# A small attention with tiled scores, a transposed context and roots for four batches, and id rows spread by DMA

## The chip, the cores and the metric

The kernel runs on one core of one Trainium2 chip. The metric is the device time of one execution in microseconds (us), the median of several. Engines: PE is TensorE (PEld its weight loads), DVE VectorE, ACT ScalarE, POOL GpSimd, SP SyncE. SBUF and PSUM are the on-chip memories; PSUM has eight banks, called A[0], A[1], B[0], B[1], C[0], C[1], D and E here.

## The reference

A language-model tower on 64 batches of 128 tokens and 128 channels, in float32:

```python
h = tok(x, token_table, pos_table, row_table, col_table, ...)   # embedding and layer norm
h = h + L0_attn(norm(h), ...)     # 8 heads of 128 channels
h = h + L0_ffn(norm(h), ...)      # 6 experts, mixed per batch
h = h + L1_attn(norm(h), ...)     # state space along the tokens
h = h + L1_ffn(norm(h), ...)
```

The two parts that the change touches:

```python
# tok: ids of token, row and column of each token
rc = concatenate([row_table[row_ids], col_table[col_ids]], -1)
x = token_table[ids] + pos_table[:T] + einsum('btd,ed->bte', rc, w_spatial) * mask
x = (x - mu) * rsqrt(var + LN_EPS) * ln_gamma + ln_beta

# L1_ffn: small attention (8 heads of 16 channels), then 8 experts
h = _layernorm(x, ln1_g, ln1_b)
q, k, v = ((h @ w + b).reshape(B, S, 8, 16) for w, b in ((wq, bq), (wk, bk), (wv, bv)))
attn = softmax(einsum('bqhd,bkhd->bhqk', q, k) / sqrt(16), -1)
x = x + einsum('bhqk,bkhd->bqhd', attn, v).reshape(B, S, D) @ wo + bo
h2 = _layernorm(x, ln2_g, ln2_b)
probs = softmax(h2 @ router_w + router_b, -1)     # the two best of 8 experts per token
...
return x + moe_out
```

The caller normalises ahead of L1_ffn, and L1_ffn normalises again; the kernel takes both norms from one set of statistics, as two roots.

## The kernel before

The program has phases, entered by all engines together. In each, every engine runs its own instruction stream, a function of a step number j, and the streams meet at semaphores. `wait(engine, semaphore, n)` stops an engine until the semaphore has n. The order on each engine is written out by hand: in step j the operations belong to different batches (j + 4, j + 3, …, j − 7), as `on(j + k)` says, so that one batch goes through the stages over several steps. `run_steps` unrolls the first and last steps and loops over four steps (two in the first attention) between.

- **First attention** (52 to 690 us, function `step`): embedding, norm, projections, scores, softmax and output for batch after batch. The token's three ids are to be compared with 96 keys on 96 partitions: the id rows lie on three partitions (`idrow`, in SBUF buffer `wide`, loaded by one DMA, L477), one matmul per batch (L1524, with the constant `spread`) copies each to 32 partitions of bank D, and VectorE compares (L1044, `onehot`). The one-hot rows times the table give the embedding.
- **Experts, state space** (692 to 1240 us): untouched.
- **Small attention** (1240 to 1656 us, functions `attend`). GpSimd takes the two roots of each batch from VectorE's statistics (L643 to L648), builds half of the masked keys `km` (L653), adds the constant of the context to `named` (L660), adds the attention's result to H (L664) and takes the second norm's root (L537, L539, L669). VectorE normalises (L1229 to `n2`, L1231 to `named`), takes statistics (L1023, L1025), each score row's maximum (L1221, with its scaling L1224), half of the masked keys (L1243), logits (L1250), `x2` (L1257), and the context over its row sums (L1265, L1268). ScalarE does the exponentials (L1419), copies transposed probabilities (L1427), keys, queries and values (L1434 to L1436), the second norm (L1442, L1443) and the transposed rows (L1458). TensorE multiplies: queries, keys, values (L1702 to L1704), scores (L1710), output and logits (L1716, L1718), transposes (L1725), context (L1731) and transposes of probabilities (L1739). The scores of eight heads are one product of queries with keys masked per head: 128 queries by 8 × 128 keys, in C[0] and C[1]. The row sums come from a column of ones beside the values.
- **Routing, scatter, expert tiles** (1656 to 1974 us). VectorE routes (from L773); 64 indirect DMAs scatter the rows, and a loop over 71 tiles computes the experts.

The waits ahead of the scores on TensorE:

```python
for h, ready in enumerate((d_km0, d_km1)):
    wait(pe, ready, j + 1)
    wait(pe, d_exp, 2 * j + h - 1)
    pe.matmul(C[h][:], qT[:, par % 2], half(km, h), start=True, stop=True).then_inc(d_s, 1)
```

Each bank is written again as soon as its own exponentials of the batch before are done.

## Time and profile before

| | us |
|---|---|
| median of 3 runs | 1976.01 |
| lowest, highest | 1974.94, 1979.14 |
| the profiled execution | 1976.2 |
| its span on the core | 1974.4 |

| engine | busy us | share of the span |
|---|---|---|
| PE | 1706.4 | 86% |
| DVE | 1340.9 | 68% |
| ACT | 1186.6 | 60% |
| POOL | 1025.4 | 52% |

The span is the time from the first to the last instruction in the trace; the profiled execution's time has 1.8 us around it. Busy time is summed over the whole program, whose phases have different limits, so the views of single stretches say more. In a view of groups each row has a line, an engine, an operation, the buffers written and read, the count, then busy time and mean length, then the idle time of the engine just before these instructions and what ended it. Buffer names are wide: `arena`, `small`, `wide` and `big` hold many things, so the line tells what it is.

### The profile page before, as it was taken

The numbers are of one execution on the slowest core, as the hardware profiler recorded it, in microseconds if no ns is written. First come the engines' busy times: TensorE is split into PE (matmuls) and PEld (weight loads), VectorE is DVE, ScalarE is ACT, GpSimd is POOL, SyncE is SP. The second block draws the span as 40 slices with busy tenths as digits, with TensorE's granted clock in tenths as the row PEclk, the third lists the DMA queues.
The fourth block names the chain that finished last, engine by engine and source line by source line (L and its number), as shares of the span: only waits on it lengthen the run. The fifth ranks groups of instructions, "written<-read, shape, count | busy, mean of one in ns | idle before, by whom it ended". The sixth has DMA issues, their size and how long they took to land.

```text
span 1974.4 us, 43647 instructions
## 1 busy us (share of the span) xinstructions
PE 1706.4 (86%) x10679; PEld 1421.0 (72%) x10680; DVE 1340.9 (68%) x3793; ACT 1186.6 (60%) x3430; POOL 1025.4 (52%) x1789
## 2 busy tenths in 40 slices
PE   3999999999999949999999968799999994208887
PEld 2899999999999837777777746477778773207776
DVE  6777777777777686777777756688887775204443
ACT  0666666666666626777777742488888883104554
POOL 2455555555555324444444430477777772574555
PEclk7999999999999959999999979799999996558999
DMA  3000000000000090000000000000000003103330
GB/s 136 1 0 0 0 0 0 0 0 0 0 0 0 2 162 1 1 0 0 0 0 0 0 6 0 1 12 11 11 11 11 11 11 96 34 30 48 48 47 17
DMA packets 53554, 34.85 MB, mean 18 GB/s; under 512 B 10403, under 2 KB 49471, under 8 KB 53367
## 3 DMA queue, kind: packets, MB, share of 16 engines
q1 hardware_dynamic: 41226, 27.99, 6.2%
q0 software_dynamic: 12272, 6.22, 2.4%
q8 instruction: 22, 0.36, 0.1%
q14 instruction: 34, 0.28, 0.0%
HBM read 19.00 MB, written 17.86 MB: 19 GB/s over the span
## 4 chain that ended last, share of the span: by engine, by line
PE 48%; issue 12%; DVE 11%; POOLq 10%; DVEq 7%; POOL 5%; ACT 4%; DMA 1%; ACTq 1%; SPq 1%
PE bank L292 19%; PE bank L1532 6%; PE bank L1556 6%; PE bank L1519 6%; PE bank L1564 3%; ACT bank L1361 3%; DVE parts L1121 3%; POOL sorted_x L678 2%; POOLq L538 2%; POOLq L647 2%; DVEq L1284 2%; POOLq L668 1%; POOLq L645 1%; DVEq L1289 1%; PE bank L1524 1%
## 5 line engine op out<-in xcount | busy, mean ns | idle before, releaser
L292 PE MATMUL bank<-parts 128*128 128x512 f32 x2304 | 596.6, 404 | 15.6 <-DVE parts L1121 4.0
L292 PEld LDWEIGHTS bank<-parts 128*128 128x128 f32 x2304 | 416.4, 190 | 140.8 <-DVE parts L1121 61.1
L613 POOL TENSOR_TENSOR parts<-arena,parts 128x512 fp32r<-128x512 f32 x128 | 164.7, 1287 | 223.7 <-ACT parts L1354 223.7
L1361 ACT ACTIVATE bank<-bank,vecT 128x512 f32<-128x512 f32 x256 | 169.5, 662 | 109.0 <-PE bank L292 106.8
L1322 ACT ACTIVATE arena<-bank,small 128x128 f32<-128x128 f32 x512 | 179.8, 377 | 81.3 <-DVE small L1040 81.3
L1329 ACT ACTIVATE arena<-bank 128x512 f32<-128x512 f32 x128 | 76.5, 597 | 152.1 <-PE bank L292 147.2
L1419 ACT ACTIVATE arena<-bank,small 128x128 f32<-128x128 f32 x512 | 146.0, 368 | 26.1 <-issue 18.3
L690 POOL DMA_INDIRECT out<-arena x71 | 110.1, 1551 | 83.1 <-DVE arena L1300 79.7
L1132 DVE TENSOR_TENSOR bank<-bank,arena 128x512 f32<-128x512 f32 x128 | 89.3, 697 | 83.8 <-ACT bank L1361 83.7
L1485 ACT ACTIVATE arena<-bank,arena 128x128 f32<-128x128 f32 x284 | 81.0, 369 | 84.9 <-PE bank L1776 84.9
L1532 PE MATMUL bank<-arena 128*128 128x128 f32 x1024 | 130.8, 281 | 0.9 <-ACT arena L1315 0.9
L537 POOL TENSOR_SCALAR small<-small 128x1 f32<-128x1 f32 x192 | 43.0, 224 | 166.9 <-DVE small L1025 161.7
L539 POOL TENSOR_TENSOR small<-small,neg_half 128x1 f32<-128x1 f32 x192 | 112.8, 587 | 29.4 <-issue 17.2
L1710 PE MATMUL bank<-arena 128*128 128x512 f32 x256 | 125.1, 612 | 3.1 <-DVE arena L1243 2.3
L1556 PEld LDWEIGHTS bank<-arena 128*128 128x128 f32 x1024 | 124.2, 192 | 4.9
L1532 PEld LDWEIGHTS bank<-arena 128*128 128x128 f32 x1024 | 119.2, 192 | 9.5 <-issue 1.1
L1519 PE MATMUL bank<-arena 128*128 128x128 f32 x1024 | 124.8, 275 | 0.0
L1556 PE MATMUL bank<-arena 128*128 128x128 f32 x1024 | 124.6, 275 | 0.0
L1731 PEld LDWEIGHTS bank<-arena 128*128 128x128 f32 x1024 | 119.4, 192 | 1.6 <-issue 1.3
L1731 PE MATMUL bank<-arena 128*128 128x17 f32 x1024 | 119.0, 259 | 0.8 <-ACT arena L1427 0.8
L1519 PEld LDWEIGHTS bank<-arena 128*128 128x128 f32 x1024 | 119.4, 192 | 0.0
L1322 ACT ACTIVATION_READ_ACCUMULATOR arena<-bank,small 128x1 f32 x512 | 111.0, 217 | 0.0
(341 smaller groups left out, 3883.2 us busy)
## 6 DMA issues: line engine op xcount, KB each, us to landing
sorted_x<-empty SPq DMA_DIRECT2D x1, 4579.5 KB, 39.0
arena<-sorted_x SPq DMA_DIRECT2D x71, 64.5 KB, 1.8
out<-big SPq DMA_DIRECT2D x16, 256.0 KB, 2.3
big<-in_L_ffn_w SPq DMA_DIRECT2D x1, 2048.0 KB, 9.3
con<-in_constants SPq DMA_DIRECT2D x1, 1731.5 KB, 8.8
out<-arena POOLq DMA_INDIRECT x71
sorted_x<-wide,arena POOLq DMA_INDIRECT x64, 2.3
arena<-in_L_ffn_W SPq DMA_DIRECT2D x1, 1023.0 KB
```

Source lines behind the costliest of these rows:

```text
L292: last = eng.matmul(dst, lhs[a], rhs[b], start=start and k == 0, stop=stop and k == 2)
L539: return pool.tensor_tensor(out, ve, neg_half[:], ALU.pow)
L613: pool.tensor_tensor(hid_lo[:, c % 4], hid[:, (c // 2) % 2], hid_hi[:, c % 4].bitcast(F32), ALU.subtract).then_inc(lo_even, 1)
L690: pool.indirect_dma_start(out.rearrange("b t d -> (b t) d"), bass.IndirectOffsetOnAxis(ap=tile_token[:, n:n + 1], axis=0), tile_y[:, n, :] ...
L1322: last = act.activation(prob[:, c, :], C[h][:, k * P:k * P + P], ACT.Exp, bias=negm[:, c:c + 1], scale=SCALE, accum_out=rsum[:, c:c + 1])
L1361: act.activation(ring[c % 4][:], ring[c % 4][:], ACT.Gelu, bias=fb1[:, c:c + 1]).then_inc(gelu_done, 1)
L1419: last = act.activation(prob2[:, par % 2, c, :], C[h][:, k * P:k * P + P], ACT.Exp, bias=negm[:, c:c + 1], scale=DK ** -0.5)
L1519: last = pe.matmul(C[h][:, k * P:k * P + P], wq[:, c, :], gws[:, c, :], start=True, stop=True)
L1532: last = pe.matmul(E[:, 0:P], pts[:, c, :], us[:, (par + 1) % 2, c, :], start=c == 0, stop=c == HEADS - 1)
L1556: last = pe.matmul(A[h][:, k * P:k * P + P], wv[:, c, :], xws[:, c, :], start=True, stop=True)
L1710: pe.matmul(C[h][:], qT[:, par % 2], half(km, h), start=True, stop=True).then_inc(d_s, 1)
L1731: last = pe.matmul(D[:, h * (DK + 1):(h + 1) * (DK + 1)], pts2[:, h, :], vals[:, (par - 2) % 4, h, :], start=True, stop=True)
```

## The change

**Id rows.** The constant `spread`, the matmul L1524 and its semaphore go. Instead SP issues six DMAs that copy each id row from memory to 32 partitions, three for the first eight batches (384 KB in all) and three for the others (2.75 MB). VectorE compares from SBUF. The next matmul of the step, which waited for the comparison, waits for another semaphore of TensorE's own stage.

**Small attention.**
- *Scores*: four matmuls of 64 rows by 256 columns. Keys are masked per half of the channels, in one VectorE operation straight from PSUM with the bias; ScalarE's key copy and GpSimd's half of the mask go. All four wait for both groups of exponentials of the batch before.
- *Row sums*: the exponentials sum (`accum_out`); VectorE takes a reciprocal of each sum repeated over 16 columns, 128 columns in all; TensorE transposes it.
- *Context*: each head's values are 32 columns wide (one half zeros), so eight matmuls write four column tiles of 32 and leave the context transposed in D; VectorE multiplies by the transposed reciprocals.
- *Logits*: eight extra columns of the value product and of the output product, put together in the routing with seven more VectorE operations there.
- *Roots*: for four batches at once, in every fourth step on GpSimd, from statistics that VectorE takes seven batches ahead. `named` comes from `n2` in two GpSimd operations. The second norm's roots also come for four.
- *Start*: two more rounds between TensorE and VectorE, and three more steps in the ramp (from −7); the ramp at the end is one step shorter.

The order on VectorE in one step of the small attention; before, from the normalised rows (L1229) to the addition of the output (L1257, `x2`) and its statistics; names with `d_` are semaphores:

```order
L1229 TENSOR_SCALAR arena<-big,small 128x128 [waits d_t3,d_rs1]
L1231 TENSOR_SCALAR wide<-big,small 128x128
L1023 BN_STATS small<-big 128x6 [waits d_rs1]
L1025 BN_AGGR small<-small 128x2
L1221 TENSOR_REDUCE small<-bank4 128x4 [waits d_s]
L1224 TENSOR_SCALAR small<-small 128x4 [waits d_exp]
L1243 TENSOR_TENSOR arena<-arena,con 128x512 [waits d_qv,d_s]
L1221 TENSOR_REDUCE small<-bank5 128x4 [waits d_s]
L1224 TENSOR_SCALAR small<-small 128x4 [waits d_exp]
L1257 TENSOR_TENSOR arena<-bank7,wide 128x128 [waits d_based,d_wl]
L1023 BN_STATS small<-arena 128x6 [waits d_rs3]
```

and after, from the reciprocal (L1265) over the normalised rows (L1272), keys (L1277), logits' part (L1279), maxima (L1257) and addition (L1289) to the statistics:

```order
L1265 RECIPROCAL arena<-small 128x128 [waits d_t3,d_exp]
L1272 TENSOR_SCALAR arena<-big,small 128x128 [waits d_based,d_t3,d_rs1]
L1277 SCALAR_TENSOR_TENSOR arena<-bank1,vecT,con 128x512 [waits d_qkv,d_s]
L1279 COPY arena<-bank1 128x8
L1257 TENSOR_REDUCE small<-bank4 128x4 [waits d_s]
L1260 TENSOR_SCALAR small<-small 128x4 [waits d_exp]
L1257 TENSOR_REDUCE small<-bank5 128x4 [waits d_s]
L1260 TENSOR_SCALAR small<-small 128x4 [waits d_exp]
L1289 TENSOR_TENSOR wide<-wide,bank7 128x128 [waits d_based,d_wl]
L1290 COPY arena<-bank7 128x8
L1050 BN_STATS small<-wide 128x6
L1052 BN_AGGR small<-small 128x2
```

The keys have moved from between the maxima to ahead of both, and a reciprocal of 128 columns stands first. The statistics of the batch to come (L1023, L1025 ahead of the maxima before) now stand behind the last two rows shown, as a second pair.

The order on GpSimd in one step; before, the row of `named` (L660), H (L664), the second root (L537 to L669), the first roots (L643 to L648) and the keys (L653):

```order
L660 TENSOR_TENSOR wide<-wide,rowsP 128x128 [waits d_n2]
L664 TENSOR_TENSOR big<-big,arena 128x128 [waits d_x2]
L537 TENSOR_SCALAR small<-small 128x1 [waits d_mv3,d_n3]
L539 TENSOR_TENSOR small<-small,neg_half 128x1
L669 TENSOR_SCALAR small<-small 128x1
L643 TENSOR_SCALAR small<-small 128x1 [waits d_mv1,d_n2]
L644 TENSOR_SCALAR small<-small 128x1
L646 TENSOR_TENSOR small<-small,neg_half 128x2
L648 TENSOR_SCALAR small<-small 128x2
L653 TENSOR_TENSOR arena<-arena,con 128x512 [waits d_qv,d_s]
```

and after, in a step with the block of roots (L650 to L658), then `scaled` and `named` (L662, L664) and H (L668):

```order
L650 TENSOR_SCALAR small<-small 128x4 [waits d_mv1,d_n2]
L651 TENSOR_SCALAR small<-small 128x4
L653 TENSOR_TENSOR small<-small,neg_half 128x8
L655 TENSOR_TENSOR small<-small 128x4
L656 TENSOR_TENSOR small<-small 128x4
L658 TENSOR_TENSOR arena<-small 128x4
L662 TENSOR_TENSOR arena<-arena 128x128 [waits d_n2]
L664 TENSOR_TENSOR wide<-arena,rowsP 128x128
L668 TENSOR_TENSOR big<-big,wide 128x128 [waits d_x2]
```

The roots have become one block of six operations ahead of the row of `named`; in the three steps after it only the last three rows stand.

The diff, cut to its core:

```diff
@@ SP @@
-            sp.dma_start(idrow[0:3, :, :], ids_rows).then_inc(ids_placed, 16)
+            for first, last, placed in ((0, 8, ids_placed), (8, nb, ids_rest)):
+                for k in range(3):
+                    sp.dma_start(idrow[32 * k:32 * k + 32, first:last, :],
+                                 ids_rows[k, first:last, :].partition_broadcast(32)).then_inc(placed, 16)
...
@@ attend on GpSimd @@
+                if par == 0 and on(j + 4):
+                    b = at(j + 4, 4)
                     wait(pool, d_n2, j + 4, own=True)
-                    wait(pool, d_mv1, j + 5, own=True)
-                    pool.tensor_tensor(rs2x, va2, neg_half[:].broadcast_to([P, 2]), ALU.pow)
+                    wait(pool, d_mv1, j + 8, own=True)
+                    pool.tensor_scalar(va2[:, :, 0], mva[:, :, 1], LN_EPS, None, ALU.add)
+                    pool.tensor_scalar(va2[:, :, 1], mva[:, :, 1], 1 + LN_EPS, LN_EPS ** 2, ALU.mult, ALU.add)
+                    pool.drain()
+                    pool.tensor_tensor(rs2x, va2, neg_half[:].unsqueeze(2).broadcast_to([P, 4, 2]), ALU.pow)
+                    pool.drain()
+                    pool.tensor_tensor(mr2x, rs2x[:, :, 1], mva[:, :, 0], ALU.mult)
+                    pool.tensor_tensor(s12, rs2x[:, :, 0], rs2x[:, :, 1], ALU.mult)
+                    pool.drain().then_inc(d_rs1, 4)
+                    pool.tensor_tensor(ratio[:, b], s12, va2[:, :, 1], ALU.mult)
+                    pool.drain()
...
                 if on(j + 2):
+                    wait(pool, d_n2, j + 3, own=True)
+                    pool.tensor_tensor(scaled[:, par % 2], n2[:, par % 2], ratio[:, at(j + 2)].broadcast_to([P, P]), ALU.mult)
+                    pool.drain()
+                    pool.tensor_tensor(named[:, at(j + 2), 0:P], scaled[:, par % 2].unsqueeze(1), ctx_bias.unsqueeze(1), ALU.add).then_inc(d_based, 1)
...
+                if par == 2 and on(j - 3):
...
@@ attend on VectorE @@
+                if on(j - 1):
+                    wait(dve, d_exp, 2 * j)
+                    wait(dve, d_t3, j + 2)
+                    dve.reciprocal(rinv2[:, (par + 1) % 2].rearrange("p (h n) -> p h n", n=DK),
+                                   rsum2[:, (par + 1) % 2].unsqueeze(2).broadcast_to([P, HEADS, DK])).then_inc(d_rinv, 1)
                 if on(j + 3):
-                    wait(dve, d_rs1, j + 4)
+                    wait(dve, d_rs1, j + 7 - k)
+                    wait(dve, d_based, j + 2)
...
+                if on(j + 1):
+                    dve.scalar_tensor_tensor(km[:, (par + 1) % 2], A[1][:, P:2 * P].unsqueeze(1).broadcast_to([P, 4, P]), bk_col,
+                                             const("head_in_half").unsqueeze(2).broadcast_to([P, 4, P]), ALU.add, ALU.mult)
+                    dve.tensor_copy(direct[:, at(j + 1), :], A[1][:, 3 * P:3 * P + MOE_E].unsqueeze(1))
+                    dve.drain().then_inc(d_km, 1)
...
+                if on(j + 7):
+                    wait(dve, d_rs1, j + 7 - k, own=True)
+                    stats(sta[:, k], mva[:, k], H[:, at(j + 7), :]).then_inc(d_mv1, 1)
                 if on(j - 2):
+                    dve.tensor_tensor(ctxT[:, par % 2], D[:, 0:P], turned[:, 1, :], ALU.mult).then_inc(d_ctx, 1)
...
@@ attend on ScalarE @@
                         last = act.activation(prob2[:, par % 2, c, :], C[h][:, k * P:k * P + P], ACT.Exp, bias=negm[:, c:c + 1],
-                                              scale=DK ** -0.5)
+                                              scale=DK ** -0.5, accum_out=rsum2[:, par % 2, c:c + 1])
...
-                    act.activation(kT, A[1][:, P:2 * P], ACT.Identity, bias=bk_col)
+                    wait(act, d_km, j + 2)
                     act.activation(qT[:, (par + 1) % 2], A[1][:, 0:P], ACT.Identity, bias=bq_col)
+                    for o in range(2):
+                        act.activation(vals[:, (par + 1) % 4, o::2, o * DK:o * DK + DK],
+                                       A[1][:, 2 * P:3 * P].rearrange("p (h o n) -> p h o n", o=2, n=DK)[:, :, o, :], ACT.Copy)
...
@@ step on TensorE @@
-                if on(j + 5):
-                    wait(pe, oh_ready, j + 5)
-                    wait(pe, g_evac, upto(j + 1))
-                    pe.matmul(D[0:TABLE_ROWS, P:2 * P], const("spread", 3), idrow[0:3, at(j + 5), :],
-                              start=True, stop=True).then_inc(bc_done, 1)
...
@@ attend on TensorE @@
                 if on(j):
                     wait(pe, d_qv, j + 1)
+                    wait(pe, d_exp, 2 * j)
+                    for k in range(2):
+                        for h in range(2):
+                            m = slice(64 * h, 64 * h + 64)
+                            last = pe.matmul(C[h][:, 256 * k:256 * k + 256], qT[m, par % 2],
+                                             km[m, par % 2, 2 * k:2 * k + 2, :].rearrange("p h k -> p (h k)"), start=True, stop=True)
...
+                    for o in range(2):
+                        for t in range(4):
+                            last = pe.matmul(D[32 * t:32 * t + 32, 0:P], vals[:, (par - 2) % 4, 2 * t + o, :], pts2[:, 2 * t + o, :],
+                                             start=o == 0, stop=o == 1)
```

## Rows read from the trace of the kernel before

**Rows 1.** Windows: stretch, length, each engine's busy time (instructions), clock, DMA.
```profile
52.00:640.00 588.00, 587.07 (x4334) 542.17 (x4333) 462.47 (x1402) 368.00 (x1296) 296.86 (x754) 1.00 0.00 0
1320.00:1600.00 280.00, 274.88 (x1889) 221.42 (x1888) 222.95 (x691) 239.56 (x738) 219.13 (x461) 0.99 0.04 11
```

**Rows 2.** Chain of waits: start, length, engine, line; end of first attention.
```profile
632.38 1.79 PE bank L1519 x16
...
642.39 1.79 PE bank L1519 x16
...
651.83 1.79 PE bank L1519 x16
```

**Rows 3.** Chain of waits by line, 1460 to 1473 us, two attention steps.
```profile
by line: issue 21.9%; POOLq L538 15.9%; POOLq L668 14.1%; POOLq L647 11.7%; POOLq L645 11.0%; POOL big L664 9.5%; POOLq L649 5.5%; POOL small L537 5.1%; POOL small L644 2.9%; POOL arena L653 2.0%; POOLq L112 1.4%; POOL small L669 0.9%; POOL
```

**Rows 4.** Scores' line: instructions, shortest/median/longest ns, first and last start.
```profile
L1710 PE MATMUL bank<-arena x256: 592/593/1221, 1255.3 to 1635.0; 128*128 128x512 f32 x128
```

**Rows 5.** Timeline, first id spread: start, length, group [idle before, releaser].
```profile
33.51 0.71 PE L1524 MATMUL bank<-wide,con 3*96 3x128 f32 x2 [5.24 <-DMA wide<-ids_rows]
```

**Rows 6.** Timelines of ScalarE: first attention, small attention, its end.
```profile
303.99 0.37 ACT L1322 ACTIVATE arena<-bank,small 128x128 f32<-128x128 f32 x1 [1.31 <-DVE small L1040]
...
305.28 0.22 ACT L1322 ACTIVATION_READ_ACCUMULATOR arena<-bank,small 128x1 f32 x1
305.37 0.38 ACT L1322 ACTIVATE arena<-bank,small 128x128 f32<-128x128 f32 x1
...
1456.95 1.14 ACT L1419 ACTIVATE arena<-bank,small 128x128 f32<-128x128 f32 x4 [0.17 <-issue]
...
1632.74 0.40 ACT L1458 ACTIVATE arena<-bank 128x256 f32<-128x256 f32 x1
```

**Rows 7.** Costliest groups: VectorE's reciprocals (busy us, mean ns, idle before).
```profile
L1265 DVE RECIPROCAL small<-bank 128x8 f32<-128x8 f32 x64 | 11.8, 184 | 3.0 <-PE bank L1731 3.0
...
L780 DVE RECIPROCAL arena<-arena 128x64 f32<-128x64 f32 x1 | 0.6, 553 | 0.1
```

**Rows 8.** Costliest groups: other VectorE operations of the small attention and L1006.
```profile
L1221 DVE TENSOR_REDUCE small<-bank 128x4 f32<-128x512 f32 x128 | 87.8, 686 | 8.5 <-PE bank L1710 8.2
...
L1025 DVE BATCH_NORM_AGGREGATE small<-small 128x2 f32<-128x6 f32 x320 | 58.3, 182 | 23.4
...
L1243 DVE TENSOR_TENSOR arena<-arena,con 128x512 f32<-128x512 f32 x64 | 44.1, 689 | 1.2 <-ACTq L1438 0.9
...
L1023 DVE BATCH_NORM_STATS2 small<-arena 128x6 f32<-128x128 f32 x128 | 37.7, 295 | 19.4 <-issue 17.7
...
L1229 DVE TENSOR_SCALAR arena<-big,small 128x128 f32 (+1 forms) x64 | 34.1, 533 | 13.5 <-POOLq L649 8.2 <-issue 5.2
...
L1224 DVE TENSOR_SCALAR small<-small 128x4 f32<-128x4 f32 x128 | 25.8, 201 | 13.5
...
L1257 DVE TENSOR_TENSOR arena<-bank,wide 128x128 f32<-128x128 f32 x64 | 18.6, 291 | 8.8 <-issue 2.9 <-ACTq L1444 0.4
...
L1006 DVE SCALAR_TENSOR_TENSOR arena<-big,bank 128x512 f32<-128x512 f32 x6 | 5.6, 1036 | 1.9 <-DMA big<-in_L_attn_bv 1.5 <-PE bank L1498 0.4
```

**Rows 9.** Costliest groups: GpSimd's.
```profile
L643 POOL TENSOR_SCALAR small<-small 128x1 f32<-128x1 f32 x64 | 32.6, 510 | 18.5 <-DVE small L1025 11.3 <-issue 3.8
...
L660 POOL TENSOR_TENSOR wide<-wide,rowsP 128x128 f32 (+1 forms) x64 | 27.8, 434 | 0.2 <-issue 0.2
...
L626 POOL TENSOR_TENSOR rstd<-rstd,neg_half 128x64 f32<-128x64 f32 x1 | 10.6, 10565 | 0.1
```

**Rows 10.** Timeline of GpSimd: pow over two elements.
```profile
1456.89 0.73 POOL L646 TENSOR_TENSOR small<-small,neg_half 128x2 f32<-128x2 f32 x1 [0.16 <-issue]
```

**Rows 11.** Timelines: a round ahead of the small attention, start of the routing.
```profile
1242.80 0.49 PE L1695 MATMUL bank<-arena 128*128 128x128 f32 x2 [1.39 <-DVEq L1212]
...
1656.39 0.69 DVE L775 TENSOR_TENSOR arena<-arena 128x512 f32<-128x512 f32 x1
```

**Rows 12.** Windows: a stretch at the end of the small attention.
```profile
1648.00:1652.00 4.00, 2.23 (x8) 1.64 (x8) 1.10 (x5) 1.28 (x5) 2.17 (x6) 0.50 0.16 46
```

More of the change, by code:

```diff
@@ L74, in constants @@
     parts["key"] = key
-    spread = np.zeros((P, TABLE_ROWS))
-    for r in range(3):
-        spread[r, 32 * r:32 * r + 32] = 1.0
-    parts["spread"] = spread
     pick = np.zeros((P, FFN_E))
@@ new lines, in attend @@
+                if on(j - 3):
+                    k = (par + 1) % 4
+                    wait(dve, d_wl, j - 2)
+                    wait(dve, d_based, j - 2)
+                    row = named[:, at(j - 3), 0:P]
+                    dve.tensor_tensor(row, row, E[:, 0:P].unsqueeze(1), ALU.add)
+                    dve.tensor_copy(logits[:, at(j - 3), :], E[:, P:P + MOE_E].unsqueeze(1))
+                    dve.drain().then_inc(d_x2, 1)
+                    wait(dve, d_rs3, j - 3 - k, own=True)
+                    stats(stc[:, k], mvc[:, k], named[:, at(j - 3), 0:P]).then_inc(d_mv3, 1)
@@ L1703, in attend @@
                     pe.matmul(A[1][:, P:2 * P], ak, turned[:, 0, :], start=True, stop=True)
[L1704 removed]
+                    pe.matmul(A[1][:, 2 * P:3 * P + MOE_E], turned[:, 0, :], av_router, start=True, stop=True).then_inc(d_qkv, 1)
                 if on(j):
                     wait(pe, d_qv, j + 1)
[L1707 to L1710 removed]
```

238 lines of the change are left out of this document (111 added, 127 removed).

## The prediction

> **What bounds the kernel now.** I read the busy time of the engines by stretch first [rows 1]. In the first attention TensorE is busy 587.07 of 588 us at granted clock 1.00: this stretch is worth what its matmuls take. In the small attention no engine stands out so: TensorE 274.88 of 280, ScalarE 239.56, VectorE 222.95, GpSimd 219.13. Full occupancy is not proof there, so I read the chain of waits. In the first attention it runs through TensorE, and the starts of one line of scores give the period [rows 2]: 632.38 to 642.39 is 10.01 us, and 642.39 to 651.83, a step in which the embedding goes on but no id row is spread, is 9.44. The spread matmul is 0.57 us of each step, though its group shows less busy time, because it stands between other work on TensorE. For the small attention the chain of two steps consists of GpSimd alone and its issue time [rows 3]: GpSimd's busy time hides the sixth of a microsecond after each drain. The step there is the span of the score matmuls over their count [rows 4]: 128 score pairs in 64 steps from 1255.3 to 1635.0 us, so (1635.0 − 1255.3)/63 = 6.02 us.
>
> **First attention.** The change takes the spread matmul away, so 59 steps (j = 0 to 58) fall from 10.01 to 9.44: 59 × 0.57 = 34 us; the ramp of five steps ahead of it, each with one spread, gives 2 more. That needs VectorE to follow in 9.44: it was busy 462.47/588 × 10.01 = 7.9 us per step [rows 1], so it does, and the comparison that it now makes from SBUF is not longer than from PSUM. What replaces the matmuls is six DMAs on SP's queue. The first id rows reached the first spread 5.24 us after TensorE went idle [rows 5]; the new first three, for eight batches, go at the same point, ahead of what is behind them. The rest (2.75 MB) is wanted three steps in, some 45 us later, so I cost it at nothing; if it came late, it would be one wait of a few microseconds, not one per step. What stands behind it on SP's queue is needed in the next phase only. First attention: −36, between −39 and −33.
>
> **Small attention, one plain step.** GpSimd loses its mask product and three of four pow calls and is not the bound any more. What then closes the loop? In the new VectorE order the reciprocal waits for the second group of exponentials, and behind it stand the normalised rows, the masked keys and the first row maximum; the first group of exponentials waits for that maximum, and the score matmuls wait for both groups, since both banks are now written together. So the step is ScalarE's two groups and then VectorE's row, one after the other; before, one bank's maxima ran beside the other bank's exponentials.
> - ScalarE: exponentials now also sum. In the first attention a group of four such starts at 303.99, its last sum ends at 305.28 + 0.22 = 305.50, and what follows starts at 305.37, 0.13 before that; four without sums take 1.14 [rows 6]. First group 1.38 to the next start, the copy of 256 columns 0.40 less 0.13 of overlap, second group 1.51, and two semaphores, estimated at 0.05 each: 3.3.
> - VectorE from there: a reciprocal over 128 columns. The rows have 8 columns at 184 ns and 64 at 553 [rows 7], a slope of 6.6 ns, so 0.98; bounds 0.9 and 1.1. Normalised rows 0.53; masked keys between 0.69 (the product it replaces) and 1.04 (the same operation from PSUM, strided); I take 0.75, since that strided row's cost lies in its stride; a small copy 0.20; maximum 0.69; its scaling 0.20 [rows 8]. Sum 3.35, less a little where neighbours run into one another: 3.2, between 2.9 and 3.6.
> - Together 6.5 us, bounds 6.2 and 6.95. The score matmuls (four of half depth; 1.9 us if they run one by one, as two of 0.6 us in two passes do now [rows 4]) lie beside VectorE's first 2.2 us, and ScalarE's query and value work lies there too.
>
> The Trainium skill ("VectorE: DVE Perf Modes", section Walkthrough, First, the fixed hardware budget) says that a reciprocal is an iterative divide with a repeat count of 8, and gives VectorE 0.96 GHz in its Specifications. That would be an estimate of 128 × 8 cycles, 1.07 us; the trace's 553 ns for 64 agrees, and the sum would move by 0.1 us a step, 6 us in all.
>
> **Every fourth step.** The roots of four batches are now taken in one block, and the block waits for the statistics of the last of them, which VectorE makes late in the same step: after its first scaling come maximum 0.69, scaling 0.20, addition 0.29, copy 0.20 and two statistics of 0.29 + 0.18 [rows 8], with drains 2.7 us. Then GpSimd: two scalings of 0.2 to 0.5, pow, two products. Pow costs 10565 ns for 64 elements and 0.73 for 2, so 0.16 per element and 1.7 for 8 [rows 9, 10]; each drain costs about 0.16 more [rows 10]. Roots at 3.3 after the statistics, then ratio, scaled row and named row, 0.2 + 0.43 + 0.43 and drains [rows 9]: 4.85. VectorE's normalised rows of the next step wait for the roots and for the named row that stands behind the block on GpSimd's queue. Without that wait they would start at 3.3 + 1.0 = 4.3 after the scaling; now 2.7 + 4.85 = 7.5. The stall is 3.2 us (2.5 to 3.8), with the keys, the maxima, ScalarE and TensorE behind it. It comes 15 times (j = 1, 5, … 57). The block of the second roots is taken two steps ahead of its use, so it costs nothing as long as GpSimd has idle time, which it has.
>
> **Edges.** Two more rounds between TensorE and VectorE before the loop, each a matmul of 0.49 [rows 11], up to three small VectorE operations of 0.2 to 0.3 [rows 8] and drains: +2.7. Seven more operations on 512 columns ahead of the routing, 0.69 each with drains between some [rows 11]: +5. The tail is shorter by a routed batch or so, since logits come with the context's product: −2.
>
> **Sum.** 63 × (6.5 − 6.02) = +30; 15 × 3.2 = +48; edges +6; first attention −36: +48 on the profiled 1976.2, which equals the median 1976.01. Forecast **2024**; its own range 1992 to 2065 (plain step −19 to +28, stall ±10, the rest ±3).
>
> **Rivals.**
> 1. *Faster: the loop doesn't close in series.* If the exponentials of the next pair overlap VectorE's row, VectorE's own occupancy is the bound: adding its rows (1.0, 0.53, 0.75, 0.2, two times 0.69 + 0.2, 0.29, 0.2, two times 0.47, product 0.29) gives 5.9, about 5.8 with overlap. Then 63 × −0.22 − 36 + 6 = −44: **1932**. For it speaks that the engines have slack; against it the waits named above. It decides when the mean step falls below 6.50: −36 + 6 + 63x = 0 at x = 0.48.
> 2. *The stall doesn't come.* GpSimd starts the block so early, or the statistics come so early, that the roots are there. Plain 6.5 only: +30 + 6 − 36 = 0: **1976**, either side. The order of VectorE's statistics behind both maxima speaks against it.
> 3. *TensorE is late.* It was busy 274.88 of 280, 5.9 us of each 6.02 [rows 1]; a transpose less and logits joined to a product make about 5.6. Four times a step the array changes between whole and tiles. From 0.23 us for each change (5.6 + 4 × 0.23 = 6.5) TensorE sets the plain step. At a lone matmul's 0.49 [rows 11] it needs 7.6; the forecast's mean step is 6.5 + 15 × 3.2/63 = 7.26, so that adds 63 × 0.3 = 19 us if the stalls hide behind it and 63 × 1.1 = 69 if they add; I take 31: **2055**. Or the clock falls: the nearest row is 2.23 us busy of 4 at clock 0.50 [rows 12]. At half the clock 5.6 us become 11; six such steps, one in ten, are 34 us, the same size.
> 4. *The change does not do what it says:* tiles run one after another. Then TensorE is as before and, since it isn't on the chain, 2024 stays.
>
> The Trainium skill ("TensorEngine Tiling (Array Packing)", section Key Properties) says that tiles work independently and that a change of tiling mode drains TensorE. No row of this trace has a tile; the first half would empty TensorE further, which rival 3 prices by the clock, the second half is rival 3's other price.
>
> **Chances.** Forecast 0.58, rival 1 0.13, rival 2 0.11, rival 3 0.17, anything else 0.01. The range reaches to rival 3's upper end and below rival 2's middle: 1962 to 2070 leaves out rival 1 and the ends. A difference of 0.2%, 4 us, is about what a measurement can tell from none. Rival 1 and half of rival 2 are faster: 0.17; 0.04 same; 0.79 slower.
>
> **What would show it.** In the changed kernel's trace: the first attention's period 9.44; the span of the score matmuls near 63 × 7.3 = 460 us; starts of scores 6.5 apart three times and 9.7 the fourth, with VectorE idle ahead of its normalised rows and released by GpSimd's named row; reciprocal near 1.0 us; pow over 8 near 1.7. The forecast is wrong if the fourth gap is missing (rival 2), if exponentials start while VectorE is still in its first row (rival 1), or if VectorE waits for scores (rival 3).

## The result and the profile after

The changed kernel takes 2030.64 us (median of 4 runs, 2029.83 to 2031.37) against 1976.94 of the kernel before: 1.0271 times as long, 95% interval 1.0254 to 1.0289. Its profiled execution took 2029.83 us with a span of 2028.0, 53.6 more than before. The forecast was 2024, the range 1962 to 2070.

Three views place the 53.6 us. First the chain of waits of the changed kernel in the first attention (start, length, engine and line; L1546 is the line of scores that was L1519):

```profile
575.98 1.79 PE bank L1546 x16
...
604.30 1.79 PE bank L1546 x16
...
641.34 1.79 PE bank L1546 x16
```

Three steps take 604.30 − 575.98 = 28.32, so 9.44 each instead of the 10.01 of [rows 2]. The last such row stands at 641.34; in the kernel before it stood at 679.43, so −38.1 us:

```profile
679.43 1.79 PE bank L1519 x16
```

Then the scores' line of the small attention, as in [rows 4]:

```profile
L1740 PE MATMUL bank<-arena x512: 376/416/792, 1221.0 to 1689.2; 64*128 64x256 f32 x171
```

and the windows of the two attentions, as in [rows 1] (busy time of TensorE, its weight loads, VectorE, ScalarE and GpSimd, then TensorE's granted clock):

```profile
52.00:640.00 588.00, 587.77 (x4481) 556.23 (x4480) 485.47 (x1481) 391.94 (x1376) 309.66 (x794) 1.00 0.00 0
1300.00:1600.00 300.00, 195.76 (x1653) 141.64 (x1651) 204.45 (x590) 202.28 (x905) 96.19 (x238) 0.87 0.03 9
```

The first scores stand at 1221.0, 34.3 us earlier than before, so the start of the small attention lost 3.8 of the 38.1. From there 468.2 us go to the last scores instead of 379.7: 7.43 a step instead of 6.03, +88.5. TensorE, 98% busy before, is busy 195.76 of 300 us, its granted clock is 0.87, and the busiest engine, VectorE, has 204.45. Nothing is full, so something waits. What is left, from the last scores to the end, gives −0.6. The sum: −38.1 + 3.8 + 88.5 − 0.6 = 53.6.

What waits is seen on VectorE. These are rows of its timeline over a little more than four steps (start, length, line, operation, then idle time before and what ended it); L1265 is the reciprocal, L1272 the normalised rows, L1257 a maximum:

```profile
1439.53 0.55 DVE L1272 TENSOR_SCALAR arena<-big,small 128x128 f32 x1 [3.78 <-POOL wide L664]
...
1445.27 0.95 DVE L1265 RECIPROCAL arena<-small 128x128 f32<-128x128 f32 x1 [0.41 <-ACT arena L1454]
...
1447.67 0.69 DVE L1257 TENSOR_REDUCE small<-bank 128x4 f32<-128x512 f32 x1 [0.55 <-PE bank L1740]
...
1451.92 0.95 DVE L1265 RECIPROCAL arena<-small 128x128 f32<-128x128 f32 x1 [0.39 <-ACT arena L1454]
...
1458.89 0.95 DVE L1265 RECIPROCAL arena<-small 128x128 f32<-128x128 f32 x1 [1.06 <-ACT arena L1454]
...
1465.19 0.95 DVE L1265 RECIPROCAL arena<-small 128x128 f32<-128x128 f32 x1 [0.18 <-ACT arena L1454]
...
1475.67 0.95 DVE L1265 RECIPROCAL arena<-small 128x128 f32<-128x128 f32 x1 [0.41 <-ACT arena L1454]
```

The reciprocals start 6.65, 6.97, 6.30 and 10.48 us apart, and this repeats in the loop: 30.40 for four steps. The long one holds some 3.8 us (3.78 in the first row, which belongs to the round before) in which VectorE stands before its normalised rows and is released by GpSimd's named row (L664), as forecast. GpSimd's own rows show the block between (L650 the first scaling, L653 pow, L664 the named row):

```profile
1464.94 0.23 POOL L650 TENSOR_SCALAR small<-small 128x4 f32<-128x4 f32 x1 [7.91 <-DVE small L1052]
...
1465.58 1.66 POOL L653 TENSOR_TENSOR small<-small,neg_half 128x8 f32<-128x8 f32 x1 [0.15 <-issue]
...
1469.22 0.46 POOL L664 TENSOR_TENSOR wide<-arena,rowsP 128x128 f32 x1 [0.25 <-issue]
```

The block starts when the statistics come and its named row ends 4.74 us later.

The 6.30 step shows the plain loop. ScalarE's first exponentials wait for the scaling of VectorE's first maximum (L1260), and the reciprocal at 1465.19 in the rows above waits for ScalarE's last ones (L1454):

```profile
1461.77 0.17 DVE L1260 TENSOR_SCALAR small<-small 128x4 f32<-128x4 f32 x1
...
1461.98 0.37 ACT L1454 ACTIVATE arena<-bank,small 128x128 f32<-128x128 f32 x1 [0.57 <-DVE small L1260]
```

In the 6.65 step the delay is TensorE's. Its scores in that step and the next (eight records each), and three windows around them:

```profile
1445.56 2.08 PE L1740 MATMUL bank<-arena 64*128 64x256 f32 x8
...
1451.94 1.13 PE L1740 MATMUL bank<-arena 64*128 64x256 f32 x8 [0.39 <-ACT arena L1454]
```

```profile
1440.00:1444.00 4.00, 0.02 (x1) 0.05 (x1) 3.27 (x11) 2.54 (x14) 0.85 (x4) 0.76 0.00 0
1444.00:1448.00 4.00, 4.00 (x16) 2.93 (x17) 2.94 (x9) 3.19 (x14) 0.84 (x3) 0.50 0.00 0
1452.00:1456.00 4.00, 2.80 (x33) 1.99 (x34) 3.54 (x9) 2.36 (x9) 2.05 (x7) 1.00 0.19 55
```

TensorE had 0.02 us of work in the four microseconds ahead; then its granted clock is 0.50, the lower of its two levels (1.2 GHz), and the scores take 2.08 instead of 1.13. The maximum at 1447.67 waited 0.55 for them. In the 6.97 step the delay is ScalarE's, ahead of the second norm (L1489):

```profile
1453.41 0.49 ACT L1489 ACTIVATE wide<-wide,small  x1 [1.52 <-POOLq L680]
```

It stood 1.52 us until GpSimd had the second roots (L680), and its later work moved back: the next reciprocal, at 1458.89, waited 1.06 us for it.

### The profile page after: what moved, and what is told of

It is laid out like the page before. It is cut to its first block, busy times and chain, and to the rows that moved or that the text cites. A ratio compares the mean times of both kernels' runs of the same rounds, so it can differ in the third digit from the quotient of the medians.

```text
span 2028.0 us, 43026 instructions
## 1 busy us (share of the span) xinstructions
PE 1603.9 (79%) x10623; PEld 1323.5 (65%) x10624; DVE 1357.0 (67%) x3805; ACT 1182.4 (58%) x3874; POOL 874.8 (43%) x1533
## 4 chain that ended last, share of the span: by engine, by line
PE 47%; DVE 14%; issue 12%; DVEq 8%; ACT 7%; POOLq 4%; POOL 4%; ACTq 1%; DMA 1%; SPq 1%
PE bank L287 18%; PE bank L1554 6%; PE bank L1578 6%; PE bank L1546 6%; ACT arena L1454 3%; PE bank L1586 3%; POOL sorted_x L691 3%; ACT bank L1394 2%; DVE parts L1148 2%; DVE small L1257 2%; PE bank L1740 2%; DVEq L1317 2%; POOLq L654 1%; DVEq L1280 1%; DVEq L1322 1%
## 5 line engine op out<-in xcount | busy, mean ns | idle before, releaser
L1355 ACT ACTIVATE arena<-bank,small 128x128 f32<-128x128 f32 x512 | 180.3, 378 | 81.0 <-DVE small L1067 81.0
L1454 ACT ACTIVATE arena<-bank,small 128x128 f32<-128x128 f32 x512 | 182.6, 382 | 34.5 <-DVE small L1260 31.5
L1731 PE MATMUL bank<-arena 128*128 128x128 f32 x128 | 34.6, 358 | 123.4 <-ACT arena L1481 123.3
L1578 PEld LDWEIGHTS bank<-arena 128*128 128x128 f32 x1024 | 124.1, 191 | 4.9
L1554 PE MATMUL bank<-arena 128*128 128x128 f32 x1024 | 124.9, 275 | 0.9 <-ACT arena L1348 0.9
L1546 PE MATMUL bank<-arena 128*128 128x128 f32 x1024 | 124.8, 275 | 0.0
L1578 PE MATMUL bank<-arena 128*128 128x128 f32 x1024 | 124.5, 275 | 0.0
L1554 PEld LDWEIGHTS bank<-arena 128*128 128x128 f32 x1024 | 119.5, 192 | 1.1 <-issue 1.1
L1546 PEld LDWEIGHTS bank<-arena 128*128 128x128 f32 x1024 | 119.4, 192 | 0.0
L1454 ACT ACTIVATION_READ_ACCUMULATOR arena<-bank,small 128x1 f32 x512 | 113.0, 221 | 0.0
L1731 PEld LDWEIGHTS bank<-arena 128*128 128x128 f32 x128 | 22.5, 221 | 136.2 <-issue 120.4
L1355 ACT ACTIVATION_READ_ACCUMULATOR arena<-bank,small 128x1 f32 x512 | 110.9, 217 | 0.0
L1740 PE MATMUL bank<-arena 64*128 64x256 f32 x512 | 91.8, 487 | 22.3 <-ACT arena L1454 22.2
L1064 DVE TENSOR_REDUCE small<-bank 128x4 f32<-128x512 f32 x128 | 88.5, 691 | 30.7 <-PE bank L1546 30.7
```

What stands on the lines that cost most here:

```text
L1064: dve.tensor_reduce(mx[:, m], heads4(C[h]), X, ALU.max)
L1355: last = act.activation(prob[:, c, :], C[h][:, k * P:k * P + P], ACT.Exp, bias=negm[:, c:c + 1], scale=SCALE, accum_out=rsum[:, c:c + 1])
L1454: last = act.activation(prob2[:, par % 2, c, :], C[h][:, k * P:k * P + P], ACT.Exp, bias=negm[:, c:c + 1], scale=DK ** -0.5, accum_out=rsu ...
L1546: last = pe.matmul(C[h][:, k * P:k * P + P], wq[:, c, :], gws[:, c, :], start=True, stop=True)
L1554: last = pe.matmul(E[:, 0:P], pts[:, c, :], us[:, (par + 1) % 2, c, :], start=c == 0, stop=c == HEADS - 1)
L1578: last = pe.matmul(A[h][:, k * P:k * P + P], wv[:, c, :], xws[:, c, :], start=True, stop=True)
```

## The experiments

Each kernel ran beside the kernel before on the same chip; the ratios are to that.

**The id rows alone.** The kernel before with the first part of the change only:

```diff
-            sp.dma_start(idrow[0:3, :, :], ids_rows).then_inc(ids_placed, 16)
+            for first, last, placed in ((0, 8, ids_placed), (8, nb, ids_rest)):
+                for k in range(3):
+                    sp.dma_start(idrow[32 * k:32 * k + 32, first:last, :],
+                                 ids_rows[k, first:last, :].partition_broadcast(32)).then_inc(placed, 16)
...
-                    pe.matmul(D[0:TABLE_ROWS, P:2 * P], const("spread", 3), idrow[0:3, at(j + 5), :],
-                              start=True, stop=True).then_inc(bc_done, 1)
```

> The kernel before with the id rows alone changed: spread by six DMAs, no spread matmul; the small attention is untouched. Theory (the two parts add): each step of the first attention falls from 10.01 to 9.44 us, 36 to 38 us in all, so about 1939 us against 1976 to 1977; the first attention's period in the trace is 9.44. Rival A (VectorE or the 2.75 MB copy takes the matmul's place): the period stays near 10 or a wait of some us stands in the fourth step; 1950 to 1977. Rival B (the gain in the changed kernel came from elsewhere): no change.

Measured: 1938.34 us, ratio 0.9814 (0.9798 to 0.9831). The chain of waits has the same period (L1525 is the line behind the scores there):

```profile
604.47 1.79 PE bank L1525 x16
...
613.91 1.79 PE bank L1525 x16
```

That is 9.44. The id rows alone give −38, as in the changed kernel, so the rest of the change costs 2030.6 − 1938.3 = +92; the profile above has 3.8 + 88.5 − 0.6 = 91.7 for it.

**First statistics a step earlier.** The changed kernel with

```diff
-                if on(j + 7):
-                    k = (par + 3) % 4
-                    wait(dve, d_rs1, j + 7 - k, own=True)
-                    stats(sta[:, k], mva[:, k], H[:, at(j + 7), :]).then_inc(d_mv1, 1)
+                if on(j + 8):
+                    k = par
+                    wait(dve, d_rs1, j + 8 - k, own=True)
+                    stats(sta[:, k], mva[:, k], H[:, at(j + 8), :]).then_inc(d_mv1, 1)
```

> The changed kernel with VectorE's first statistics taken one step earlier (eight batches ahead, one more ramp step), so that the block of four roots can start before the step in which its results are wanted; the same operations. Theory (the 10.48 us step is the chain statistics, roots, ratio, scaled, named, then normalised rows): the four steps 10.48, 6.65, 6.97, 6.30 become about 6.3, 6.3, 7.0, 6.3, so 15 x 4.5 = 67 us less: about 1963 us. Rival A (VectorE's statistics now wait for the block instead): about half of the stall comes back, 1990 to 2000. Rival B (TensorE at its lower clock or the tiles set the long step): 2025 to 2031.

Measured: 1966.96 us, ratio 0.9949 (0.9932 to 0.9965); 63.7 us less than the changed kernel. The steps are 6.30, 6.30, 6.97, 6.30: the 10.48 is gone, and with it the 6.65: the granted clock from 1300 to 1600 us is 0.96 instead of 0.87. The chain of the stall is shown; that the 6.65 came from the lower clock behind the stall agrees with it.

**Second norm a step later.**

```diff
-                if on(j - 6):
-                    k = (par + 2) % 4
-                    wait(act, d_hadd, j - 5)
-                    wait(act, d_rs3, j - 2 - k)
+                if on(j - 7):
+                    k = (par + 1) % 4
+                    wait(act, d_hadd, j - 6)
+                    wait(act, d_rs3, j - 3 - k)
```

> The changed kernel with the second norm's application (ScalarE, in place on the named row) one step later, so that ScalarE doesn't wait for the block of the second roots in the step in which that is made. Theory: the 6.97 us step, in which ScalarE stood 1.52 us ahead of its norm, becomes 6.3: 15 x 0.67 = 10 us less, about 2020 us. Rival A: the block on GpSimd now starts later and holds up the named row of the next steps: no gain or a few us slower, 2030 to 2040. Rival B (the 6.97 comes from somewhere else): 2031, with a step of 6.97 left.

Measured: 2020.4 us, ratio 1.0224 (1.0207 to 1.0242): 10.2 us less than the changed kernel. The 6.97 step is 6.38, and the 10.48 and 6.65 are still there.

**Both.**

> The changed kernel with both moves, first statistics a step earlier and second norm a step later. Theory: every step of the small attention 6.3 us, the length of the chain ScalarE's two groups and VectorE's row from reciprocal to first maximum; 2031 - 67 - 10 = about 1954 us, clock near 1 in the loop. Rival A (one of the moves makes the other wait): 1965 to 2000. Rival B (without stalls the loop overlaps and VectorE's own 5.7 us set the step): 63 x 0.6 less still, about 1916 us.

Measured: 1961.95 us, ratio 0.9927 (0.9910 to 0.9943): 68.7 us less than the changed kernel, not 77. Three steps of four are 6.30 and the fourth 6.38, as with the later norm alone. The two gains together are 5 us short of their sum, and the steps account for little of it: from the first scores to the last the later norm saves 7.5 us here (406.4 to 398.9) and 8.3 in the changed kernel (468.2 to 459.9). Why the rest is missing outside the steps isn't shown. The scores' line, with (1620.6 − 1221.7)/63 = 6.33 a step:

```profile
L1740 PE MATMUL bank<-arena x512: 376/376/792, 1221.7 to 1620.6; 64*128 64x256 f32 x171
```

So without the stalls the changed attention is still 0.3 us a step slower than the old one. If the prediction is right, this remainder is the loop in series; the next runs test that.

**The reciprocal twice**, in the changed kernel:

```diff
+                    dve.reciprocal(spare.rearrange("p (h n) -> p h n", n=DK),
+                                   rsum2[:, (par + 1) % 2].unsqueeze(2).broadcast_to([P, HEADS, DK]))
```

> The changed kernel with the reciprocal over 128 columns taken twice (once into a spare buffer). If VectorE's row from the reciprocal to the first maximum closes the loop in series with ScalarE's two groups, each of the three plain steps of four grows by the reciprocal's 0.87 to 0.95 us, and the step with the stall doesn't (VectorE stands 3.8 us there, behind the reciprocal): 48 x 0.9 = 43 us more, about 2074 us. Rival A (the loop overlaps, VectorE only 5.7 us busy of 6.3): 48 x 0.3 = 14 us more, 2045. Rival B (the stalls too grow, so the reciprocal stands ahead of what they wait for): 63 x 0.9 = 57, 2087.

Measured: 2053.08 us, +22.4, half of what the theory expected. The first of the two reciprocals in each step:

```profile
1404.99 0.95 DVE L1266 RECIPROCAL arena<-small 128x128 f32<-128x128 f32 x1 [0.47 <-ACT arena L1457]
...
1412.09 0.95 DVE L1266 RECIPROCAL arena<-small 128x128 f32<-128x128 f32 x1 [0.17 <-ACT arena L1457]
...
1422.55 0.95 DVE L1266 RECIPROCAL arena<-small 128x128 f32<-128x128 f32 x1 [0.40 <-ACT arena L1457]
...
1429.65 0.95 DVE L1266 RECIPROCAL arena<-small 128x128 f32<-128x128 f32 x1 [0.39 <-ACT arena L1457]
...
1436.84 0.95 DVE L1266 RECIPROCAL arena<-small 128x128 f32<-128x128 f32 x1 [0.47 <-ACT arena L1457]
```

Steps of 7.10, 10.46, 7.10 and 7.19: the long step grows by nothing, and the three short ones are now nearly equal. The 6.30 grew by 0.80, the 6.65 and 6.97 only by 0.45 and 0.22. Their delays were beside VectorE's row, not added to it, so they hide the second reciprocal in part. To separate this, the same in the version without stalls:

**The reciprocal twice, with both moves.**

> The version with both moves (even steps of 6.30 to 6.38 us, 1961.95 us), with the reciprocal over 128 columns taken twice. In the changed kernel this cost 22 us, not 43, since two of its three short steps held delays on other engines beside which the second reciprocal lay. Theory (ScalarE's groups and VectorE's row are in series): here nothing hides it, each step grows by 0.81, the pitch of two reciprocals: 63 x 0.81 = 51 us less what the two steps of 6.38 already hold, about 2010 us, steps of 7.1. Rival (the loop overlaps, and only VectorE's occupancy counts, 5.0 us busy of 6.3): at most 63 x 0.3 = 19 us, 1981 or below.

Measured: 2010.1 us, ratio 1.0167 (1.0148 to 1.0185), +48 against 1961.95. Two starts:

```profile
1348.19 0.95 DVE L1266 RECIPROCAL arena<-small 128x128 f32<-128x128 f32 x1 [0.28 <-ACT arena L1457]
...
1355.30 0.95 DVE L1266 RECIPROCAL arena<-small 128x128 f32<-128x128 f32 x1 [0.38 <-ACT arena L1457]
```

That is 7.11 in three steps of four, and 7.19 in the fourth: 0.81 more than without. An operation more in VectorE's row costs its full pitch (the time from its start to the next one's) in every step, though VectorE, busy 248.60 us from 1300 to 1600, isn't full. The loop is in series.

**The tiles in another order**, in the changed kernel:

```diff
-                    for k in range(2):
-                        for h in range(2):
+                    for h in range(2):
+                        for k in range(2):
```

> The changed kernel with the four score matmuls in another order, so that the two of one half of the rows follow each other and the halves alternate no more. If tiles of different halves ran side by side (eight records in 1.13 us), the four now take up to 1.9 us. Theory: they lie beside VectorE's 2.2 us from reciprocal to keys, so plain steps stay 6.3; only the step after the stall, in which VectorE waited 0.55 us for scores at the lower clock, grows, at most 15 x 0.8 = 12 us: 2031 to 2043. Rival A (TensorE is on the chain): 63 x 0.75 more, 2075 or above. Rival B (the order doesn't matter to the array): 2031 and 1.13 us again.

Measured: 2030.58 us against 2030.64; the eight records take the same time:

```profile
1452.21 1.14 PE L1740 MATMUL bank<-arena 64*128 64x256 f32 x8 [0.39 <-ACT arena L1454]
```

That is rival B: the order of the tiles makes no difference to the time.

**Opening the loop.** On the version with both moves: each half of the scores waits for its own bank, both maxima come first on VectorE, and the keys follow ScalarE's values:

```diff
-                    wait(pe, d_exp, 2 * j)
-                    for k in range(2):
-                        for h in range(2):
+                    wait(pe, d_km, j + 1)
+                    for h in range(2):
+                        wait(pe, d_exp, 2 * j + h - 1)
+                        for k in range(2):
...
+                if on(j):
+                    largest(0)
+                    largest(1)
                 if on(j - 1):
                     wait(dve, d_exp, 2 * j)
...
-                    wait(dve, d_qkv, j + 2)
+                    wait(dve, d_qv, j + 2)
...
-                    wait(act, d_km, j + 2)
+                    wait(act, d_qkv, j + 2)
```

> The kernel with both moves (first statistics a step earlier, second norm a step later), and in addition the serial loop opened: each half of the score matmuls waits for its own bank's exponentials only, VectorE takes both maxima first and then reciprocal, normalised rows and keys, and the keys wait for ScalarE's values rather than the other way round. Tiles of one half then follow each other. Theory: no chain of ScalarE's groups and VectorE's row is left, so the fuller engine sets the step, ScalarE 5.75 or VectorE 5.7: steps of 5.8 to 5.9 us, 63 x 0.45 = 28 us less than the 1962 measured with both moves: about 1934 us, below every other version. Rival A (tiles of one half no longer run side by side and TensorE becomes late): steps stay near 6.3, 1955 to 1965. Rival B (a new chain through values, keys and scores): longer than 6.3, above 1965.

Measured: 1949.6 us, ratio 0.9872 (0.9855 to 0.9888); 12 us less, not 28. Counted at the last row of VectorE's step (L1302), three steps of four are 5.81, 5.93 and 5.81, as the theory said, the fourth 7.49, where VectorE's statistics wait for GpSimd's block:

```profile
1429.59 0.29 DVE L1050 BATCH_NORM_STATS2 small<-big 128x6 f32 x1 [1.14 <-POOLq L657]
```

The block needs the normalised rows to be done, and those had moved back in the step. So the next run moves them to the front.

**Rows first.** In that version, the normalised rows (L1272 of the changed kernel, with their waits) stand ahead of the maxima.

> The version with split scores, with VectorE's normalised rows moved to the front of its step, ahead of both maxima. In the split version three steps of four took 5.81 to 5.93 us and the fourth 7.49, in which VectorE's statistics waited 1.14 us for the block of roots; the block waits for these rows, which had moved 2.7 us back in the step. Theory: the block starts 2.7 us earlier, the wait goes, four steps are 23.4 instead of 25.05 us: 15 x 1.65 = 25 us less than 1949.6, about 1925 us. Rival A (the rows now hold up the first maximum by their 0.25 us and more): 1925 + 63 x 0.2 = 1938. Rival B (the wait comes from the block's length, not its start): about 1950.

Measured: 1941.5 us, ratio 0.9826 (0.9807 to 0.9846); 8 us less, not 25. Counted at the same row the steps are 6.00, 5.89, 6.68 and 5.86: 24.43 for four instead of 25.04, where 23.4 was expected. The wait for the block is gone, but one step stays long. In it VectorE stands 0.49 us ahead of its normalised rows, and the trace names nothing that it waited for; the cause stays open:

```profile
1387.38 0.35 DVE L1267 TENSOR_SCALAR arena<-big,small 128x128 f32 x1 [0.49 <-issue]
```

In two rounds of the loop a wait for TensorE follows the long step. These are the scores on TensorE and the first maximum on VectorE in one of them, two windows around them, and a window of the round behind it:

```profile
1367.24 2.09 PE L1742 MATMUL bank<-arena 64*128 64x256 f32 x8
```

```profile
1369.35 0.69 DVE L1257 TENSOR_REDUCE small<-bank 128x4 f32<-128x512 f32 x1 [0.76 <-PE bank L1742]
```

```profile
1362.00:1366.00 4.00, 2.15 (x29) 1.58 (x29) 3.44 (x8) 2.62 (x16) 2.55 (x6) 1.00 0.00 0
1366.00:1370.00 4.00, 4.00 (x18) 2.81 (x18) 2.56 (x9) 2.42 (x10) 2.12 (x6) 0.57 0.00 0
1390.00:1394.00 4.00, 2.36 (x17) 1.83 (x18) 3.08 (x12) 3.69 (x17) 2.75 (x9) 1.00 0.00 0
```

TensorE's granted clock was 0.57 there, the scores took 2.09 us and VectorE waited 0.76. In the round behind it TensorE had as little work from 1387.20 to 1391.20 (2.15 us) and the clock stayed at 1.00. So 2.15 us of work in four came ahead of the fall in one place and ahead of none in the other; what decides isn't shown.

**A small reciprocal.** On top of it, VectorE takes the reciprocal of the eight sums, and GpSimd copies it to 128 columns:

```diff
-                    dve.reciprocal(rinv2[:, (par + 1) % 2].rearrange("p (h n) -> p h n", n=DK),
-                                   rsum2[:, (par + 1) % 2].unsqueeze(2).broadcast_to([P, HEADS, DK])).then_inc(d_rinv, 1)
+                    dve.reciprocal(rinv8[:, (par + 1) % 2], rsum2[:, (par + 1) % 2]).then_inc(d_rinv, 1)
...
+                    pool.tensor_copy(rinv2[:, (par + 1) % 2].rearrange("p (h n) -> p h n", n=DK),
+                                     rinv8[:, (par + 1) % 2].unsqueeze(2).broadcast_to([P, HEADS, DK])).then_inc(d_wide, 1)
```

> The version with the rows first (1941.5 us; steps 6.00, 5.89, 6.68, 5.86, mean 6.1), with VectorE's reciprocal taken over 8 columns and spread to 128 by a copy on GpSimd, which is busy 117 of 300 us there. Theory: VectorE loses 0.95 and gains 0.17 us a step, and is the engine that sets the plain steps; ScalarE's 5.75 is next: 63 x 0.25 = 16 us less, about 1925 us. Rival A (the copy comes late on GpSimd, behind the block of roots, and the transposes wait for it): the fourth step grows by a microsecond or two, 1941 to 1965. Rival B (the long step of 6.68, in which the score matmuls took 2.09 us at the lower clock and VectorE waited 0.76 for them, becomes more frequent): about 1941.

Measured: 1902.06 us, ratio 0.9618 (0.9601 to 0.9635), the shortest of all: 39 us less than with the large reciprocal, over twice what was expected. The groups of the two operations, and the windows of the attention:

```profile
L669 POOL COPY arena<-small 128x128 f32<-128x128 f32 x64 | 18.6, 291 | 70.4 <-DVE small L1281 70.4
...
L1281 DVE RECIPROCAL small<-small 128x8 f32<-128x8 f32 x64 | 13.1, 204 | 1.6 <-ACT arena L1459 0.8 <-issue 0.3
```

```profile
1300.00:1560.00 260.00, 222.85 (x2007) 169.34 (x2007) 205.09 (x702) 239.02 (x1096) 125.92 (x327) 1.00 0.04 12
```

Steps of 5.21, 5.97, 5.53 and 5.33, mean 5.51 instead of 6.11. VectorE lost 0.75 a step, and ScalarE, 239.02 of 260, is now the fuller engine at 5.07 a step; I had 5.75, adding rows that overlap, and so expected too little. The granted clock is 1.00 here, but it was so too in about half of the rounds of the version before. This is such a round, of four steps:

```profile
1386.60:1411.02 24.42, 17.22 (x172) 12.67 (x168) 20.00 (x61) 20.03 (x93) 9.68 (x24) 1.00 0.04 11
```

Four steps at the full clock fell from 24.42 to 22.04, 0.6 a step or 38 us in 63, so nearly all of the 39 us is the shorter row's and not the clock's.

**The small reciprocal without the split.**

> The version with both moves (1961.95 us, steps of 6.33 in the mean, scores not split), with the reciprocal over 8 columns on VectorE and its spread to 128 on GpSimd. Theory (ScalarE's groups and VectorE's row in series, the reciprocal in the row): the row loses 0.95 - 0.17 = 0.78 us, VectorE's later work 0.78 too: steps of 5.55, 63 x 0.78 = 49 us less, about 1913 us, most of the way to the 1902 of the version with split scores. Rival A (TensorE's scores, 1.13 us after the exponentials, and its wait end last now): at most 0.5 us a step, 1930. Rival B (only the split lets the smaller reciprocal count): about 1960.

Measured: 1930.45 us, ratio 0.9763 (0.9746 to 0.9780); 31.5 us less than with both moves, not 49. In the serial loop the row from reciprocal to first maximum is

```profile
1374.33 0.20 DVE L1271 RECIPROCAL small<-small 128x8 f32<-128x8 f32 x1 [0.39 <-ACT arena L1459]
1374.57 0.46 DVE L1277 TENSOR_SCALAR arena<-big,small 128x128 f32 x1
...
1375.95 0.69 DVE L1263 TENSOR_REDUCE small<-bank 128x4 f32<-128x512 f32 x1 [0.20 <-issue]
```

1375.95 − 1374.33 = 1.62 us. Four steps in a row have 1.66, 1.49, 1.62 and 1.51, mean 1.57, against 2.03, 2.05, 2.13 and 2.04, mean 2.06, in the version with both moves: 0.49, not 0.78. The normalised rows take 0.35 to 0.46 behind the short reciprocal instead of 0.25 behind the long one, and in one step of four another 0.18 of idle time stands ahead of them. 63 × 0.49 = 31, as measured.

## Why the prediction was right, point by point

- **First attention, −36**: −38.1. The period was right to the hundredth; the ramp ahead of the first step gave 3.8 us (first scores at 48.44 instead of 52.23) where 2 were forecast.
- **Plain step, 6.5**: 6.30 where no other delay stands in the step. From the scaling's end at 1461.94 to the reciprocal at 1465.19 ScalarE's part takes 3.25 (forecast 3.3), so VectorE's is 3.05 (3.2). Its rows: reciprocal 0.95 (0.98), normalised rows 0.25 (0.53), keys 0.74 (0.75). The wrong row was that of the normalised rows, taken from a mean at another place in the order. That the loop is in series was right, as the second reciprocal showed.
- **The stall, 3.2**: 3.78 idle, and 10.48 against 6.30 in the step, 4.2. The block was right (4.74 against 4.85, pow 1.66 against 1.7), but GpSimd began it 0.24 us after the statistics' end, and they ended at 2.76 instead of 2.7 after the scaling: 7.7 in all for 7.5, and VectorE began another 0.25 behind that. Without the wait it would have begun earlier than forecast, at 4.1 instead of 4.3: ScalarE's 3.25 and the pitch of the reciprocal, 0.87. And after the wait the normalised rows took 0.55 instead of 0.25.
- **"The block of the second roots … costs nothing"**: wrong. GpSimd has idle time, but the block isn't taken two steps ahead of its use, as the prediction has it: ScalarE waits for it in the step in which it is made, 0.67 in one step of four, 10 us in all (run with the norm a step later).
- **TensorE's clock**, rival 3's second price: it was in the result as a small part beside the forecast, 0.35 in the step after each stall. Its first price, a dear change between array and tiles, didn't come: the product behind the scores starts at 1453.01, 0.06 before the end of the scores that began at 1451.94 (ends of matmuls are modelled in the profile). Behind that product the next one, with no change between them, starts 0.17 before its end (rows below). An estimate from these rows is 0.1 us for a change, where the rival needed 0.23, and it lies beside VectorE's row.

```profile
1453.01 0.50 PE L1747 MATMUL bank<-arena 128*128 128x136 f32 x2
...
1453.34 0.27 PE L1752 MATMUL bank<-con,arena 128*128 128x128 f32 x1
```

- **Edges, +6**: +3.8 at the start for 2.7; at the end −0.6 for +3. The seven operations ahead of the routing take 1709.56 − 1704.69 = 4.87 as forecast (rows below), the tail is 5 us shorter, not 2.

```profile
1704.69 0.69 DVE L789 TENSOR_TENSOR arena<-arena 128x512 f32<-128x512 f32 x1 [4.11 <-ACTq L317]
...
1709.56 0.69 DVE L800 TENSOR_REDUCE arena<-arena 128x64 f32<-128x512 f32 x1
```

The small attention came to +88.5 instead of +78: the forecast had the plain step 0.2 too long and the stall 1 us too short, and the two delays of 0.35 and 0.67 were missing. In four steps 30.40 was measured and 3 × 6.5 + 9.7 = 29.2 forecast; over fifteen rounds that would be 18 us, but the first and last rounds were shorter than the rest (long steps of 8.0 to 9.0 there). Against these 10.5 us stand 2.1 of the first attention and 2.8 of the edges, so that +53.6 was measured where +48 was forecast. The two terms that carry the forecast, the loop in series and the stall, are shown; that the total came out so near is in part luck, since errors of both signs cancelled.

Two rules of the Trainium skill were drawn on. From the Trainium skill's page "VectorE: DVE Perf Modes" (section Walkthrough, First, the fixed hardware budget) the prediction made an estimate of 1.07 us for the reciprocal; it took 0.953 in the mean, so the slope between two rows was nearer. The Trainium skill's page "TensorEngine Tiling (Array Packing)" (section Key Properties) says that tiles work independently: the trace agrees, with 1.13 us for as many columns as took 1.88 before; eight records of at least 0.376 us each (the scores' line above) fit into it, in either order. The same section says that a change of tiling mode drains TensorE: the rows here allow for some 0.1 us of it.

## What to carry to other kernels

When a step is rebuilt so that two engines wait for each other's whole group instead of halves, add their rows, not their busy times: in the changed kernel nothing was over 70% busy, and once the stalls were gone a further operation cost its full pitch. Work taken for several batches at once must start a whole step ahead of its first use; the same block was dear at one place and free one step earlier. Take the reciprocal of the compact sums and let an idle engine spread it: that was worth 31 and 39 us in two versions. Of a change with two parts, time the parts alone: one of these gained 38 us and the other cost 92.

## What was not expected of the hardware

- The score tiles need 1.13 us in either order of the halves, where two full products took 1.88; the context in column tiles takes 0.64 for sixteen records, where sixteen over the array's full width took 1.86. The rows (after, then before):

```profile
1454.93 0.64 PE L1762 MATMUL bank<-arena 128*32 128x128 f32 x16 [1.20 <-ACT arena L1462]
```

```profile
1452.98 1.88 PE L1710 MATMUL bank<-arena 128*128 128x512 f32 x4
...
1455.42 1.86 PE L1731 MATMUL bank<-arena 128*128 128x17 f32 x16
```

- The same scaling of 128 columns takes 0.25 us behind the reciprocal of 0.95, 0.35 to 0.46 behind that of 0.20, and 0.55 after the long wait.
- The stall had a second cost on TensorE: behind four microseconds with 0.02 us of work the next scores took 2.08 us instead of 1.13, at the granted clock of 0.50. In the version with the rows first the clock fell to 0.57 behind four microseconds with 2.15 of work, and behind another four with as much it didn't.
